# Layer-0 scores in two row halves, two biases added in PSUM by a product, and new slot lists, in a two-layer cross-attention and feed-forward kernel

## The chip, the cores and the metric

The kernel runs on one core of one Trainium2 chip. The metric is device time in microseconds (us), the median of three runs. The engines are named as the profile names them: PE is the matmul engine, PEld its weight loads, DVE, ACT and POOL the vector, scalar and GpSimd engines, SP the engine that issues every DMA.

## The reference

A batch of 8 sequences of 512 rows of width 512 goes through two layers, each a cross-attention and a feed-forward part with a residual sum. The context has 77 rows for each sequence.

```python
x = x + _L0_xattn_ref(_layernorm(x), ctx_1024, mask, ...)   # 16 heads of 32, masked
x = x + _L0_ffn_ref(_layernorm(x), packed_weight, weight_scale, bias)   # rows quantised, ternary weights
x = x + _L1_xattn_ref(_layernorm(x), ctx_1024, Wq, bq, Wk, bk, Wv, bv, Wo, bo)   # 16 heads of 64
x = x + _L1_ffn_ref(_layernorm(x), w_freq_real, w_freq_imag, bias)   # real part of ifft(fft(x) @ w)
```

The last part is one product with a real 512x512 matrix, which the kernel makes once from the spectrum. The two biases of the title are `bo`, added behind the product with `Wo`, and the bias of the last part, which the code calls `bf1`.

## The kernel before

**Stages.** For each sequence b the stages are W (queries of layer 0), X (attention of layer 0 and its feed-forward part, fills `pv` and `f`), Y (queries and attention of layer 1, fills `q` and `pv`) and Z (the product with `Wo`, fill `out`, and the last feed-forward part, fill `f`). Every f32 operand of a product is split into a high and a low f16 half, and a product is three matmuls, high by high, high by low and low by high (`products`, L264 to L266). S is the preparation, which scales and splits the weights once, builds the real matrix and makes all keys and values.

**Units.** The attention of a sequence and a layer is cut into 8 units. A unit of X is 128 query rows by 8 heads. PE writes its scores into two banks (`scores`, L1543 for the mask row and L264 to L266 for the products). DVE takes the maximum of each head (L1382, L1384). Then, for a unit in `HEADWISE`, ACT does eight exponentials, each with its sum accumulated (L1033, L1039). For any other unit DVE subtracts (L1388), ACT does one exponential (L1043) and DVE sums (L1394). DVE inverts the sums (L1397), POOL scales the probabilities (L885), and ACT makes the high half (L1052). The low half is made by POOL (L890) for a unit in `LOW_BY_POOL`, otherwise by DVE (L1402). Last, SP issues a transposing DMA into `prT` (L637), from which PE takes the product with the values.

**Layer norms.** ACT makes the high half `xh` of normalised rows (L1064), ACT or POOL the f32 rows `xn` (L1067, L900), DVE the low half (L1320), and SP issues the transposing DMA (L653).

**Order.** There is no scheduler. Time is cut into slots, 18 to an iteration, and each engine walks through the same list of slots. `FILLS` says which products PE does in a slot, `UNITS` whose scores are due, `APPLY`, `LOWER` and `BIAS` when rows are normalised, lowered and given a bias. Iterations -1, 0, 1 and 7 to 11 have lists of their own (`OWN_...`); iterations 2 to 6 share one. PE writes the scores of the next slot ahead of the fills of this one. A fill takes one of four PSUM banks of `wb`, drained a slot later by ACT and DVE, and the fourth fill after it waits for that bank.

**Biases.** All three residual biases (`bf0`, `bo`, `bf1`) are added on POOL to the residual rows in SBUF (`add_bias`, L911), ahead of the sum of the product that they belong to. That sum waits for them (`biased`).

**Queues.** SP issues DMAs in order, and a wait at its head holds all behind it. In iterations 2 to 6 it issues in slot 4 the store of a finished sequence, the keys of layer 1 (L606) and the values of layer 1 (L626), and in slot 5 the next x.

The products that the change touches are written so:

```python
o = sc[:, U % 2, gg, 0:GK]
pe.matmul(o.rearrange("p (h n) -> p h n", h=4), ones[:, :], mrow[:, :, :].broadcast_to([P, 4, KEYS]), start=True, stop=False)
ins = products(pe, o.rearrange("p (j n) -> p j n", j=4), lambda h: q0T[:, h, g, tok],
               lambda h: k0b[:, :, g, h, :], False, True)
```

Here `g` counts groups of four heads of width 32. They lie on the 128 partitions, and `k0b` is block-diagonal in them: four blocks of 77 columns, each zero outside the 32 partitions of its head.

## Time and profile before

| | |
|---|---|
| median of 3 runs | 1041.44 us (1041.18 to 1041.49) |
| profiled execution | 1037.5 us from the first to the last instruction |
| PE busy | 897.2 us, 86% |
| DVE busy | 835.0 us, 80% |
| ACT busy | 648.9 us, 63% |
| POOL busy | 579.0 us, 56% |
| chain that ended last | PE 36%, DVE 27%, ACT 11%, POOL 10%, DMA 7%, issue 6%, SP's queue 3% |

The span is the profiled execution's own time as the profile has it. The median lies 3.9 us above it: what a launch needs around the first and the last instruction. The busy time of PE includes the time in which a matmul's last columns run through the array, so that it is above what PE spends on columns. The chain is followed back from the last instruction, at each step to what released it.

### The profile page before, as it was taken

The page shows a single profiled execution, that of the slowest core. Times are in us where ns is not written, and L with a number is a line of the kernel's source. Part 1 is how long each engine was busy: PE and PEld are TensorE (multiplying, and loading weights), DVE is VectorE, ACT ScalarE, POOL GpSimd, SP SyncE. Part 2 cuts the span into 40 slices and gives each one's busy share as a digit, 9 for nine tenths or more (in the row PEclk, how much of TensorE's full clock was granted, in tenths as well). Part 3 has the DMA queues.
Part 4 walks back from the last instruction along what each step waited for, and adds up shares of the span by engine and source line. Part 5 has one row for each costly group of instructions (what it writes and reads, how often), then busy time and mean ns, then how long its engine had stood idle before and what let it go on. Part 6 is the DMA issues. An engine that isn't in the chain of part 4 may idle for free.

```text
span 1037.5 us, 17964 instructions
## 1 busy us (share of the span) xinstructions
PE 897.2 (86%) x6236; PEld 495.0 (48%) x6236; DVE 835.0 (80%) x1451; ACT 648.9 (63%) x1808; POOL 579.0 (56%) x588
## 2 busy tenths in 40 slices
PE   0799798978679988998899899989999998799587
PEld 0447574544335544554445445545554454444343
DVE  7997869799887898789978997899788968845724
ACT  2538853676865696669666966796578746525710
POOL 3306664543654678467747774776478636715513
PEclk9999999988889999999999999999999999899989
DMA  8871669594757566847593858485857554622605
GB/s 290 144 174 29 129 137 158 159 226 94 139 85 150 83 127 109 196 74 134 104 201 68 151 99 194 80 146 100 186 95 132 106 132 82 123 41 65 115 8 162
DMA packets 352904, 130.39 MB, mean 126 GB/s; under 512 B 333487, under 2 KB 342640, under 8 KB 349999
## 3 DMA queue, kind: packets, MB, share of 16 engines
q1 hardware_dynamic: 352815, 129.25, 61.0%
q8 instruction: 49, 0.80, 0.3%
q14 instruction: 40, 0.33, 0.1%
HBM read 33.57 MB, written 15.96 MB: 48 GB/s over the span
## 4 chain that ended last, share of the span: by engine, by line
PE 36%; DVE 27%; ACT 11%; POOL 10%; DMA 7%; issue 6%; SPq 3%; ACTq 0%; DVEq 0%; POOLq 0%
PE wb L264 10%; PE wb L265 10%; PE wb L266 10%; ACT pr L1039 5%; DMA prT<-ph 4%; POOL pr L885 3%; DVE xh L1320 3%; PE wb L1581 3%; DVE ph L1402 3%; DVE parts L1117 2%; ACT xh L1064 2%; DVE mx L1382 2%; DVE xr L1336 2%; POOL xr L911 2%; POOL xn L900 2%
## 5 line engine op out<-in xcount | busy, mean ns | idle before, releaser
L885 POOL TENSOR_TENSOR pr<-pr,sm 128x616 f32<-128x616 f32 x128 | 177.8, 1389 | 225.9 <-DVE sm L1397 225.9
L1039 ACT ACTIVATE pr<-scores,bound,factor 128x77 f32<-128x77 f32 x576 | 230.5, 420 | 8.5 <-POOL ph L890 2.1
L264 PE MATMUL wb<-xT,wq_hl 128*128 128x512 f16 (+1 forms) x400 | 151.5, 379 | 15.5 <-DMA xT<-xh 8.2
L265 PE MATMUL wb<-xT,wq_hl 128*128 128x512 f16 (+1 forms) x400 | 151.4, 378 | 0.0
L266 PE MATMUL wb<-xT,wq_hl 128*128 128x512 f16 (+1 forms) x400 | 151.2, 378 | 0.0
L1052 ACT ACTIVATE ph<-pr 128x618 f16<-128x618 f32 x128 | 93.5, 731 | 46.6 <-POOL pr L885 33.2
L1039 ACT ACTIVATION_READ_ACCUMULATOR pr<-scores,bound,factor 128x1 f32 x576 | 119.5, 207 | 0.0
L264 PE MATMUL wb<-wo_hl,qc 128*128 128x512 f16 x276 | 105.6, 383 | 5.5 <-DVE x L1336 3.2
L266 PE MATMUL wb<-wo_hl,qc 128*128 128x512 f16 x276 | 105.6, 383 | 0.0
L265 PE MATMUL wb<-wo_hl,qc 128*128 128x512 f16 x276 | 105.6, 383 | 0.0
L1320 DVE TENSOR_TENSOR xh<-xn,xh 128x1024 f16<-128x1024 f32 x48 | 76.9, 1601 | 22.7 <-ACT xn L1067 9.4
L1581 PE MATMUL wb<-prT,v1b 103*64 103x512 f16 x576 | 73.6, 414 | 20.8 <-DMA prT<-ph 20.8
L1336 DVE SCALAR_TENSOR_TENSOR xr<-wb,factor,xr 128x512 f32<-128x512 f32 x72 | 52.4, 737 | 38.8 <-PE wb L266 38.6
L1402 DVE SCALAR_TENSOR_TENSOR ph<-pr,ph 128x618 f16<-128x618 f32 x72 | 74.9, 1040 | 9.7 <-ACT ph L1052 9.7
L890 POOL TENSOR_TENSOR ph<-pr,ph 128x618 f16<-128x618 f32 x56 | 75.8, 1353 | 5.1 <-ACT ph L1052 5.1
L911 POOL TENSOR_TENSOR xr<-xr,bf_b 128x512 f32<-128x512 f32 x48 | 74.2, 1568 | 7.0 <-ACT xh L1064 6.5
L1064 ACT ACTIVATE xh<-xr,shift,rstd 128x512 f16<-128x512 f32 x72 | 55.9, 812 | 34.3 <-POOL shift L878 30.6
L873 POOL TENSOR_SCALAR rstd<-moments 128x2 f32<-128x2 f32 (+1 forms) x49 | 16.4, 335 | 106.9 <-DVE moments L1291 106.1
L264 PE MATMUL scores<-k1b,qc 128*128 128x154 f16 x224 | 49.6, 240 | 28.6 <-ACT pr L1039 16.8
L990 ACT ACTIVATE qc<-wb,bq_s 128x512 f16<-128x512 f32 x56 | 37.6, 691 | 49.1 <-PE wb L266 49.0
L264 PEld LDWEIGHTS wb<-xT,wq_hl 128*128 128x128 f16 x400 | 39.5, 99 | 60.0 <-issue 12.6
L1283 DVE BATCH_NORM_STATS2 stats<-xr 128x6 f32<-128x512 f32 x96 | 64.6, 689 | 2.5
(232 smaller groups left out, 2443.0 us busy)
## 6 DMA issues: line engine op xcount, KB each, us to landing
xr<-in_x SPq DMA_DIRECT2D x6, 1024.0 KB, 5.9
out_x<-xr SPq DMA_DIRECT2D x5, 1024.0 KB, 5.1
xr<-in_wk SPq DMA_DIRECT2D x3, 1024.0 KB, 6.9
xr<-in_wq SPq DMA_DIRECT2D x3, 1024.0 KB, 10.2
xr<-in_wv SPq DMA_DIRECT2D x3, 1024.0 KB, 5.7
k1b<-scr_k SPq DMA_DIRECT2D x16, 154.0 KB, 4.3
scr_k<-k1b SPq DMA_DIRECT2D x7, 308.0 KB, 5.9
x<-in_x SPq DMA_DIRECT2D x2, 1024.0 KB, 7.3
```

What stands on the lines that cost most here:

```text
L264: pe.matmul(out, lhs(0), rhs(0), start=start, stop=False, **kw)
L265: pe.matmul(out, lhs(0), rhs(1), start=False, stop=False, **kw)
L266: return pe.matmul(out, lhs(1), rhs(0), start=False, stop=stop, **kw)
L885: pool.tensor_tensor(v, v, s, ALU.mult).then_inc(probs_ready, 1)
L890: pool.tensor_tensor(ph[:, U % 2, 1, :, :, 0:CH], pr[U % 3][:, :, 0:GKP].rearrange("p g (c n) -> p g c n", c=3), ph[:, U % 2, 0, :, :, 0:C ...
L911: ins = pool.tensor_tensor(xs(b)[:, t, :], xs(b)[:, t, :], k[bias][:, :], ALU.add)
L1039: ins = act.activation(pr[U % 3][:, h // 4, cols], sc[:, U % 2, h // 4, cols], ACT.Exp, bias=bound[:, U % 2, h:h + 1], scale=k["factor"][: ...
L1052: act.activation(ph[:, U % 2, 0, :, :, 0:CH], pr[U % 3][:, :, 0:GKP].rearrange("p g (c n) -> p g c n", c=3), ACT.Copy, scale=1.0 if (stage ...
L1064: ins = act.activation(xh[:, n % 2, t - pair, 0, :], xs(b)[:, t, :], ACT.Identity, bias=shift[:, j, t:t + 1], scale=rstd[:, j, t:t + 1])
L1320: dve.tensor_tensor(xh[:, n % 2, :, 1, :], xn[:, :, :], xh[:, n % 2, :, 0, :], ALU.subtract).then_inc(ln_lowered, 1)
L1402: dve.scalar_tensor_tensor(out=ph[:, U % 2, 1, :, :, 0:CH], in0=pr[U % 3][:, :, 0:GKP].rearrange("p g (c n) -> p g c n", c=3), scalar=PS, ...
L1581: return pe.matmul(bank[column:column + H1, :], v1b[0:CH, slot, h, g, :], prT[0:CH, :, g // 2, h1, g % 2, c, :], start=start, stop=stop, s ...
```

## The change

It has five parts, and the diff below is cut to them.

1. The scores of a unit of X are formed in two row halves. The matmul array is used as an upper and a lower half of 64 rows each (`tile_position`). Each half holds two heads of every group of four and writes a bank of its own. A unit was 8 matmuls of 308 columns over 128 rows, and is 14 over 64 rows: 2 of 308 columns (the mask) and 12 of 154, taken by turns from the upper and the lower half. Heads are put in another order on the partitions for that (two loads of biases in pieces, two weight splits as two instructions instead of one), and the mask row is loaded twice.
2. `bo` and `bf1` are no longer added on POOL. They are split into three bf16 rows once (`added_row`), and each fill `out` and each fill `f` of Z ends with one more matmul of 512 columns, which adds the row in PSUM. The residual sum no longer waits for POOL. `bf0` stays on POOL.
3. `HEADWISE` gains X 5 (in sequences 2 to 5). `LOW_BY_POOL` has 6 units instead of 7: X 3 comes, X 4 and X 7 go. Sequences 0, 1, 6 and 7 have lists of their own.
4. Slot lists. In the shared list one fill `f` of Z goes from slot 0 to slot 1, the second half of layer norm 2 from slot 6 to 5, and the remaining `bf0` pairs from slots 9 and 15 to 10 and 14. The other iterations have some 40 entries moved by a slot or two.
5. Loads. In the shared iterations SP issues the keys of layer 1 in slot 0 and the values in slot 2 (both in slot 4 before), the store in slot 5 (4 before) directly ahead of the next x, and keys and values of layer 0 a slot earlier. The wait for three bias rows ahead of loading `bo` and `bf1` is gone.

```diff
-FILLS = [[("Z", "f", 0), ("Z", "f", 1), ("Z", "f", 2)],
-         [("Z", "f", 3)],
+FILLS = [[("Z", "f", 0), ("Z", "f", 1)],
+         [("Z", "f", 2), ("Z", "f", 3)],
...
-BIAS = {9: [(3, 0), (1, 0)], 15: [(1, 2)], 16: [(2, 2)], 17: [(3, 2), (2, 0)]}
+BIAS = {14: [(1, 2)], 10: [(1, 0)]}
-HEADWISE = {("X", 0), ("X", 2), ("X", 4), ("X", 6), ("X", 7), ("Y", 1), ("Y", 3), ("Y", 4), ("Y", 6)}
+HEADWISE = {("X", 0), ("X", 2), ("X", 4), ("X", 5), ("X", 6), ("X", 7), ("Y", 1), ("Y", 3), ("Y", 4), ("Y", 6)}
-LOW_BY_POOL = {("X", 1), ("X", 4), ("X", 5), ("X", 6), ("X", 7), ("Y", 0), ("Y", 1)}
+LOW_BY_POOL = {("X", 1), ("X", 3), ("X", 5), ("X", 6), ("Y", 0), ("Y", 1)}
+EACH = {"store": 5, "load k1": 0, "load v1": 2, "load x": 5, "load k0": 7, "load v0": 12}
...
+            def added_row(n):
+                v, o = unsplit[:, n, :], added[:, n, :]
+                pool.wait_ge(added_in, 16 * 2)
+                pool.tensor_scalar(o, v, 1.0, None, ALU.mult).then_inc(row_step, 1)
...
+                if stage == "X":
+                    row_halves = [(r, slice(r * H1, (r + 1) * H1), sc[:, U % 2, r, 0:GK].rearrange("p (j n) -> p j n", j=4)) for r in range(2)]
+                    for r, rows, o in row_halves:
+                        pe.matmul(o, ones[rows, :], mrow[rows, :, :].broadcast_to([H1, 4, KEYS]), start=True, stop=False,
+                                  skip_group_check=True, tile_position=(r * H1, 0))
+                    for gg in range(2):
+                        for h, h1 in ((0, 0), (0, 1), (1, 0)):
+                            for r, rows, o in row_halves:
+                                ins = pe.matmul(o[:, 2 * gg:2 * gg + 2, :], q0T[rows, h, 2 * half + gg, tok], k0b[rows, 2 * r:2 * r + 2, 2 * half + gg, h1, :],
+                                                start=False, stop=gg == 1 and h == 1, skip_group_check=True, tile_position=(r * H1, 0))
...
                 for j in range(ND1):
-                    ins = products(pe, o, lambda h: qc[:, h, j, t * P:(t + 1) * P], lambda h: k["wo"][:, h, j, :],
-                                   j == 0, j == ND1 - 1)
-                ins.then_inc(bank_full, 1)
+                    products(pe, o, lambda h: qc[:, h, j, t * P:(t + 1) * P], lambda h: k["wo"][:, h, j, :], j == 0, False)
+                pe.matmul(o, pick[:, 0, :], added[:, 0, :], start=False, stop=True).then_inc(bank_full, 1)
...
-                    dve.wait_ge(biased, BIASED[2, n - n % 2, b] + 1)
                     add_to(use, f[:, F_OUT:F_OUT + 1])
```

On PE, in the shared list, a unit of X stood so ahead of a fill `f` of Z (`m_hl` is the real matrix, `mrow` the mask row, `k0b` the keys of layer 0):

```order
L1543 MATMUL scores<-mrow,ones 128x308
L264 MATMUL scores<-k0b,q0T 128x308
L265 MATMUL scores<-k0b,q0T 128x308
L266 MATMUL scores<-k0b,q0T 128x308
L1543 MATMUL scores<-mrow,ones 128x308
L264 MATMUL scores<-k0b,q0T 128x308
L265 MATMUL scores<-k0b,q0T 128x308
L266 MATMUL scores<-k0b,q0T 128x308
L264 MATMUL wb<-m_hl,xT 128x512
```

Now, at the end of such a fill and around the product of Y with its values (`v1b`), PE has:

```order
L327 MATMUL wb<-m_hl,xT 128x512
L1776 MATMUL wb<-bo_b,pick 128x512
L1683 MATMUL scores<-mrow,ones 128x308 x2
L1688 MATMUL scores<-k0b,q0T 128x154 x12
L1728 MATMUL wb<-prT,v1b 64x512 x36
```

The unit has six matmuls more, and the fill ends with the row of `bf1` (which lies in the tile `bo_b` now, with `pick` as its weights).

On POOL, before, this stood between the two layers' attention, at the end of a shared iteration:

```order
L885 TENSOR_TENSOR pr<-pr,sm 128x2x308
L900 TENSOR_SCALAR xn<-xr,rstd,shift 128x512 x2
L911 TENSOR_TENSOR x<-x,bf_b 128x512 x2
L885 TENSOR_TENSOR pr<-pr,sm 128x2x308
L911 TENSOR_TENSOR xr<-xr,bo_b 128x512 x2
L885 TENSOR_TENSOR pr<-pr,sm 128x2x308
L900 TENSOR_SCALAR xn<-x,rstd,shift 128x512 x2
L911 TENSOR_TENSOR xr<-xr,bf_b 128x512 x2
L911 TENSOR_TENSOR x<-x,bo_b 128x512 x2
L885 TENSOR_TENSOR pr<-pr,sm 128x2x308
```

Now the same place is:

```order
L1011 TENSOR_TENSOR x<-x,bf_b 128x512 x2
L986 TENSOR_TENSOR pr<-pr,sm 128x2x308
L1001 TENSOR_SCALAR xn<-xr,rstd,shift 128x512 x2
L986 TENSOR_TENSOR pr<-pr,sm 128x2x308 x2
L1001 TENSOR_SCALAR xn<-x,rstd,shift 128x512 x2
L986 TENSOR_TENSOR pr<-pr,sm 128x2x308
```

Three pairs of bias additions are gone from it, and the fourth, of `bf0`, stands ahead of the rows.

On SP, before, in a shared iteration from slot 17 to slot 6:

```order
L637 DMA_TRANSPOSE prT<-ph 128x12x128 x5
L674 DMA out_x<-xr 128x2048
L606 DMA k1b<-scr_k 64x1232 x2
L626 DMA v1b<-scr_v 77x512
L626 DMA v1b<-scr_v 26x512
L626 DMA v1b<-scr_v 51x512
L626 DMA v1b<-scr_v 52x512
L626 DMA v1b<-scr_v 25x512
L626 DMA v1b<-scr_v 77x512
L637 DMA_TRANSPOSE prT<-ph 128x12x128
L664 DMA xr<-in_x 128x2048
L637 DMA_TRANSPOSE prT<-ph 128x12x128
```

And now, over the same slots:

```order
L677 DMA k1b<-scr_k 64x1232 x2
L710 DMA_TRANSPOSE prT<-ph 128x12x128 x2
L697 DMA v1b<-scr_v 77x512
L697 DMA v1b<-scr_v 26x512
L697 DMA v1b<-scr_v 51x512
L697 DMA v1b<-scr_v 52x512
L697 DMA v1b<-scr_v 25x512
L697 DMA v1b<-scr_v 77x512
L710 DMA_TRANSPOSE prT<-ph 128x12x128 x3
L726 DMA_TRANSPOSE xT<-xh 128x16x128
L747 DMA out_x<-xr 128x2048
L737 DMA xr<-in_x 128x2048
```

The eight loads of keys and values no longer stand between two transposes of X in one piece, and the store of one sequence is followed at once by the load of x into the same buffer.

## Rows read from the trace of the kernel before

**Rows 1.** Two periods: length, busy us (count) of PE, PEld, DVE, ACT, POOL; clock, DMA.

```profile
483.17:585.50 102.33, 94.34 (x682) 50.89 (x681) 87.77 (x153) 73.19 (x217) 67.08 (x67) 1.00 0.66 130
585.50:686.54 101.04, 94.56 (x682) 50.44 (x681) 86.56 (x153) 73.17 (x217) 67.10 (x67) 1.00 0.67 130
```

**Rows 2.** PE's waits from 594 to 695 us; total, times, longest.

```profile
PE wb L264 <- DMA xT<-xh: 1.7, 1, 1.7
PE wb L1581 <- DMA prT<-ph: 1.3, 2, 1.0
PE wb L264 <- DVE x L1336: 1.0, 1, 1.0
PE wb L1615 <- DVE qc L1327: 1.0, 1, 1.0
PE scores L264 <- DVE qc L1329: 0.9, 1, 0.9
PE scores L264 <- ACT pr L1039: 0.9, 1, 0.9
```

**Rows 3.** The chain that ended last, in order of time; start, us, what.

```profile
483.17 1.66 POOL pr L885
...
490.54 2.79 POOL xr L911 x2
...
497.33 2.22 DVE xh L1320
...
568.66 2.19 ACT pr L1039 x11
...
585.50 1.66 POOL pr L885
```

**Rows 4.** POOL's timeline from 490 to 504 us; start, length, instruction.

```profile
490.50 3.48 POOL L911 TENSOR_TENSOR xr<-xr,bo_b 128x512 f32<-128x512 f32 x2
...
500.63 3.06 POOL L911 TENSOR_TENSOR xr<-xr,bo_b 128x512 f32<-128x512 f32 x2
```

**Rows 5.** PE's timeline behind a unit of X.

```profile
506.83 0.29 PE L266 MATMUL scores<-k0b,q0T 128*128 128x308 f16 x1
506.96 0.38 PE L264 MATMUL wb<-m_hl,xT 128*128 128x512 f16 x1
507.18 0.38 PE L265 MATMUL wb<-m_hl,xT 128*128 128x512 f16 x1
```

**Rows 6.** PE's timeline: scores of Y, then the first matmuls of 64 columns wide.

```profile
589.98 0.23 PE L265 MATMUL scores<-k1b,qc 128*128 128x154 f16 x1
590.04 0.23 PE L266 MATMUL scores<-k1b,qc 128*128 128x154 f16 x1
590.20 0.62 PE L1581 MATMUL wb<-prT,v1b 103*64 103x512 f16 x4
```

**Rows 7.** PE's timeline: the last matmul of that kind, then a unit of X.

```profile
515.58 0.38 PE L1581 MATMUL wb<-prT,v1b 103*64 103x512 f16 x1
515.89 0.31 PE L1543 MATMUL scores<-mrow,ones 128*128 128x308 bf16 x1
```

**Rows 8.** PE's timeline: a whole fill of that kind.

```profile
511.88 4.08 PE L1581 MATMUL wb<-prT,v1b 103*64 103x512 f16 x36 [1.09 <-DMA prT<-ph]
```

**Rows 9.** The chain in products of 64 columns (X with its values).

```profile
533.42 0.03 PE wb L266
```

**Rows 10.** Groups of instructions by line and shape; busy us, mean ns, idle before.

```profile
L1320 DVE TENSOR_TENSOR xh<-xn,xh 128x1024 f16<-128x1024 f32 x48 | 76.9, 1601 | 22.7 <-ACT xn L1067 9.4 <-POOL xn L900 8.6 <-ACT xh L1064 4.7
L1388 DVE TENSOR_TENSOR pr<-scores,mx 128x616 f32<-128x616 f32 x56 | 44.8, 800 | 1.9
```

**Rows 11.** SP's timeline: issues between two transposes of X.

```profile
523.47 1.86 SPq L606 DMA_DIRECT2D k1b<-scr_k  x2
525.37 2.60 SPq L626 DMA_DIRECT2D v1b<-scr_v  x6
```

**Rows 12.** SP's waits over the span; total, times, longest.

```profile
SPq L724 <- POOL qc L850: 6.9, 1, 6.9
```

More of the change, by code:

```diff
@@ L70, in lag, with headwise, low_by_pool, rows_by_pool @@
+def headwise(stage, u, b):
+    return (stage, u) in OWN_HEADWISE.get(b, HEADWISE)
+def low_by_pool(stage, u, b):
+    return (stage, u) in OWN_LOW.get(b, LOW_BY_POOL)
+def rows_by_pool(j, pair, b):
+    return (j, pair) in OWN_ROWS.get(b, ROWS_BY_POOL)
+class Count:
+    def __init__(self):
+        self.base, self.local = 0, 0
+    def next(self):
+        self.local += 1
+        return self.base + self.local
 def lag(stage, what, n):
@@ L835, in settle, with bias_row @@
                 pool.wait_ge(pool_idle, settled.next())
[L837 removed]
+            def bias_row(name, b, o, f, n, row=0):
                 settle()
@@ L1035, in exp @@
                         act.wait_ge(*probs_lo(U - 3))
-                    act.wait_ge(bounded, sum(1 for v in UNIT if UNIT[v] <= U and v[:2] in HEADWISE))
+                    act.wait_ge(bounded, sum(1 for v in UNIT if UNIT[v] <= U and headwise(*v)))
                     for h in range(8):
@@ L1417, in _ @@
             for g, (i, s) in enumerate(SLOTS):
-                if (i, s) == (-1, 0):
+                if (i, s) == WHEN["DVE maximum WV0"]:
                     maximum("WV0", wv0_in)
+                if (i, s) == WHEN["DVE with bias WV0"]:
                     with_bias("WV0", 1, vb0[0:1, :])
+                if (i, s) == WHEN["DVE split low WK0"]:
                     split_low("WK0")
-                if (i, s) == (-1, 2):
+                if (i, s) == WHEN["DVE maximum WF 0"]:
                     maximum("WF", wf_in, 0, 8)
+                if (i, s) == WHEN["DVE split low WV0"]:
@@ L1424, in _ @@
                     split_low("WV0")
+                if (i, s) == WHEN["DVE rows low first 0"]:
                     rows_low(*FIRST_ROWS[0])
+                if (i, s) == WHEN["DVE with bias WQ0"]:
                     with_bias("WQ0", 1, k["bq0"][:, :])
-                if (i, s) == (-1, 3):
+                if (i, s) == WHEN["DVE maximum WF 1"]:
                     maximum("WF", wf_in, 1, 8)
-                if (i, s) == (-1, 7):
+                if (i, s) == WHEN["DVE ternary"]:
                     ternary()
+                if (i, s) == WHEN["DVE joined maximum WF"]:
@@ L1431, in _ @@
                     joined_maximum("WF", 2)
+                if (i, s) == WHEN["DVE rows low first 1"]:
                     rows_low(*FIRST_ROWS[1])
-                if (i, s) == (-1, 10):
-                    maximum("WK1", wk1_in, 0, 1)
-                if (i, s) == (-1, 11):
+                if (i, s) == WHEN["DVE maximum WK1 0"]:
+                    maximum("WK1", wk1_in[0], 0, 1)
+                if (i, s) == WHEN["DVE split low WQ0"]:
                     split_low("WQ0")
+                if (i, s) == WHEN["DVE mask rows"]:
@@ L1444, in _ @@
+                if (i, s) == WHEN["DVE split low WF 0"]:
                     split_low("WF", 0)
+                if (i, s) == WHEN["DVE split low WF 1"]:
                     split_low("WF", 1)
+                if (i, s) == WHEN["DVE pads"]:
                     pads()
+                if (i, s) == WHEN["DVE spectrum factor"]:
                     spectrum_factor()
+                if (i, s) == WHEN["DVE with bias WK1"]:
                     with_bias("WK1", 2, kb1[:, :])
-                if (i, s) == (0, 4):
+                if (i, s) == WHEN["DVE split low WK1 0"]:
@@ L1459, in _ @@
+                if (i, s) == WHEN["DVE maximum WV1 1"]:
+                    maximum("WV1", wv1_in[1], 1, 1)
+                if (i, s) == WHEN["DVE with bias WV1"]:
+                    with_bias("WV1", 2, k["bf1"][0:1, :], k["bf1"][64:65, :])
+                if (i, s) == WHEN["DVE split low WV1 0"]:
                     split_low("WV1", 0)
+                if (i, s) == WHEN["DVE split low WV1 1"]:
                     split_low("WV1", 1)
-                if (i, s) == (1, 0):
+                if (i, s) == WHEN["DVE maximum WQ1 0"]:
```

402 lines of the change are left out of this document (248 added, 154 removed), and 136 rows, old and new, of tables (OWN_APPLY, OWN_BIAS, OWN_FILLS, OWN_HEADWISE).

## The prediction

> **What bounds the kernel now.** I read the page first, then busy times over one batch, then PE's waits, then the chain, and last the timelines of PE, POOL and SP where the change touches them.
>
> From the third sequence on the trace repeats with a period of about 101.7 us: the chain passes the same POOL instruction at 483.17 and 585.50 [rows 3], and the two periods between such points take 102.33 and 101.04 us [rows 1]. In them PE is busy 94.3 and 94.6 us, DVE 87.8 and 86.6, ACT 73.2, POOL 67.1. PE is nearest to full, but it still stands for 8.0 and 6.5 us in a period. PE's waits name what ended 6.8 us of such standing in one period [rows 2]. Two kinds are to be told apart. 3.3 us lie at the seam between two sequences, where PE waits for the probabilities of Y (`prT`, 1.3) and for banks that DVE drains (L1336 1.0, L1327 1.0). 3.5 us lie in the query products of Y (the transposed rows 1.7, DVE 0.9, ACT 0.9).
>
> The seam is where POOL counts. The chain runs there over scaling probabilities, then bias additions (2.79 us in one piece), then rows, then DVE's `xh` (2.22 us) [rows 3]. POOL does three pairs of `bo` and `bf1` additions in that stretch, 3.48, again 3.48 and 3.06 us [rows 4], while units of Y and X queue behind them for their scaling. DVE is slowed as well: `xh` takes 2.22 us there and 1.60 in the mean [rows 3, 10].
>
> **The change part by part.**
>
> *Row halves.* Matmuls of 308 columns start 0.13 us apart [rows 5], so a unit of X takes 8 x 0.134 = 1.07 us. If the two halves run side by side, a pair costs what one matmul does: 0.13 us for the mask and six times 0.067 us for 154 columns (Y's start 0.06 to 0.07 us apart [rows 6]), 0.53 us in all. The trace has no row halves. It has the array cut the other way: 36 matmuls of 512 columns and half the width take 4.08 us [rows 8], 0.113 each, where a full one takes 0.22 [rows 5], so those do run in pairs. The bounds are therefore 0.53 us (side by side) and 1.07 us (one after the other), and I take 0.53, as the nearest row is of a split array. The saving is 0.54 us a unit.
>
> Cutting the array has a price at both edges. Into the cut, the next matmul starts 0.16 us after one of 154 columns instead of 0.067 [rows 6]; out of it, 0.31 us after one of 512 instead of 0.22 [rows 7]. That is 0.09 us each way and 0.18 to 0.19 a unit, less where two units of X follow each other or PE stands anyway. What remains is 0.35 us a unit, 2.8 us for 8 units, 22 us for 64. The Trainium skill, TensorEngine Tiling (Array Packing), Key Properties, says that a change of the tiling mode drains the engine; the trace agrees, at the 0.09 us above. Were the change of mode free, the sum would be 34 us instead of 22.
>
> A price for each matmul is the other thing that could eat the saving, as a unit has 14 instead of 8. The chain steps through products of 64 columns at 0.03 us each [rows 9], which is 64 columns at 2.4 GHz (the granted clock is 1.00 of it [rows 1]), weight loads included; nothing of that kind is seen, and I set it at nothing. The Trainium skill, the same page, Instruction Overhead, states about 60 cycles of overhead for a matmul; an estimate from that figure is 25 ns x 14 = 0.35 us a unit, which would leave the row halves no gain at all. The rows go against it; it is a rival below.
>
> *Biases in PSUM.* 64 matmuls of 512 columns at 0.22 us are 13.8 us of PE, 1.7 us in a period. They are all on PE's queue, and 48 of them in the stretch where PE is nearly full, so I count them whole. PE's own work then falls by 2.8 - 1.7 = 1.1 us in a period. The array's work is thus nearly a wash, and the matmul for the bias eats most of what the halves give.
>
> What POOL loses is larger: 8 additions in a period, at 1.5 to 1.7 us each [rows 4], 12 to 14 of its 67 us. Most of the three pairs at the seam (10.0 us) falls out of a stretch that the chain goes through. Behind it DVE is next: it is full there too, so that PE's wait cannot shrink by 10 us, only by what it was. I take the 3.3 us at the seam [rows 2] as gone, and the 3.5 us in Y's queries as staying, because ACT, DVE and the transposes end those and the change does not shorten them. Bounds: 0 (DVE simply takes over) and 6.8 us (the whole). The removed waits for `biased` I count at nothing: POOL ends none of PE's waits [rows 2].
>
> *Engine split.* X 5 turns headwise in four sequences. ACT then does 16 instructions for it, 11 of which take 2.19 us [rows 3], so some 3.2 us, less one exponential; ACT has 28 us free in a period [rows 1], so this hides unless the exponentials of X 5 end a wait of PE. DVE loses one subtraction of 0.80 us [rows 10] and a sum of like size, and gains one low half (6 instead of 7 on POOL). Together I set it at 0, with 2 us a period either way as the bound.
>
> *Loads.* Keys and values of layer 1 take SP 1.86 + 2.60 us between two transposes of X [rows 11]; spread over slots 0 and 2 they delay nothing there. Against it, the next x now stands directly behind the store into the same buffer, and waits for it to land with the transposes queued behind. In the old order those 4.5 us of issues covered the store's landing; so the cover moves and is not gained, and X 4 is held in place of X 3. I count 0, with 2 us a period as the bound of a loss.
>
> *First two sequences and the end.* In the preparation SP waited 6.9 us once, ahead of loading `bo` and `bf1` [rows 12]; this goes. Six more small loads at the start, five more POOL instructions for each bias row and a few DVE instructions come. The stretch is bound by DVE and by loads, so I take 3 us of gain there, and 2 us at the end, where POOL's additions go and PE's matmuls come; the bounds are 0 and 12 us for both together.
>
> *Sum.* Six sequences in the steady stretch, each 1.1 + 3.3 = 4.4 us: 26.4. With 3 and 2 it is 31 us. The profiled execution's 1037.5 us become 1006; with the 3.9 us by which the median lies above, 1010 us.
>
> **The rivals.**
>
> *PE's work only.* DVE, full at the seam, takes POOL's place in the chain, and PE stands as long as before. For it speaks that DVE and POOL are loaded in the same stretch; against it, that part of DVE's time there is its own waiting on POOL's traffic (2.22 us for `xh` at the seam, 1.60 in the mean). Then 22 - 13.8 = 8 us remain: 1033 us.
>
> *The whole of PE's standing goes.* The moved slots and loads also close the gaps in Y's queries. Then 1.1 + 6.8 = 7.9 us a period, 47 us over six, with 5 for both ends: 989 us. For it speaks that POOL and SP, which feed those rows and transposes, both have fewer instructions ahead of them; against it, that the chain of rows, transposes and exponentials in that stretch keeps its instructions.
>
> *Halves one after the other: slower.* If a pair takes twice 0.067 us, a unit costs 1.07 us as before plus 0.19 us of switching, and PE does 12 + 13.8 = 26 us more. PE is then the bound all the way, and takes what it gains at the seam (20 us) in return: 1041 + 26 - 20 = 1047 us. The point from which PE has more to do than before is a pair of about 0.09 us: the unit must stay under 1.07 - 0.19 - 0.22 = 0.66 us, less 0.13 for the mask, over six. For it speaks only that no row shows row halves; against it, the pairs of [rows 8].
>
> *A price for each matmul.* If starting 14 matmuls instead of 8 eats the 0.35 us that a unit keeps, 0.025 us for each of the 14, PE does 13.8 us more than before and gains the 20 us at the seam and the 5 at the ends: 1041 + 14 - 25 = 1030 us. The products of 64 columns speak against it, as they leave no room for such a price [rows 9]. This is the overhead that the Trainium skill's page on tiling states.
>
> *Nothing.* Gains at the seam are handed back where SP waits for a store, 2 us a period, and by ACT, 2 us a period: 1041 us.
>
> **How the numbers follow.** A difference of 0.2%, 2 us, is about what a measurement of this kernel can tell from no change. The forecast, from 990 to 1024 us, gets 0.55; PE's work only, 1024 to 1039, 0.17; a price for each matmul, in the same band, 0.03; the whole of the standing and more, under 990, 0.12; nothing, 0.04; slower, 0.09. Faster is the sum of the first four, 0.87. The likeliest is 1010 us. The range from 980 to 1036 leaves out the slower case, no change, and the upper and lower ends of two others, together about 2 in 10.
>
> **What would show it.** In the changed kernel's profile: pairs of matmuls of 154 columns that start together, the next pair 0.067 us on, and a unit of X in about 0.55 us; matmuls of `bo_b` 0.22 us apart; POOL near 53 to 55 us a period; a period of about 97 us, in which PE's waits for `prT` and L1327 at the seam are gone and those in Y's queries stay. The prediction is wrong if pairs start 0.13 us apart, if DVE ends what POOL ended at the seam, or if the exponentials of X 5 or the load of x behind its store show up among PE's waits.

## The result, and the profile after

| | median us | lowest to highest | runs |
|---|---|---|---|
| before, beside it | 1041.31 | 1035.20 to 1041.49 | 4 |
| changed | 1022.84 | 1020.87 to 1024.13 | 4 |

The ratio is 0.9854, with a 95% interval from 0.9833 to 0.9876: 1.5% faster, where 3.0% was forecast. Two later sets of six runs gave 1023.1 and 1022.7 us, ratios 0.9866 [0.9844, 0.9887] and 0.9855 [0.9830, 0.9880]. The medians of the table alone would make 0.982, as three of the four runs before took 1041 us; in the five later sets the kernel before took 1036.6 to 1037.6 us in the median, so the gain is some 14 to 15 us. The profiled execution took 1021.88 us, 1.8 us above its span; the 3.9 us that the forecast added to its span are thus no fixed price.

First the page of the changed kernel: busy time by engine, the chain, and the group that answers to the `xh` row of [rows 10].

```profile
PE 881.5 (86%) x6641; PEld 479.5 (47%) x6684; DVE 820.4 (80%) x1454; ACT 657.0 (64%) x1872; POOL 490.9 (48%) x527
...
PE 55%; DVE 22%; ACT 7%; DMA 6%; issue 5%; POOL 4%; SPq 2%; another core or an unknown queue 0%; ACTq 0%; DVEq 0%; POOLq 0%
...
L1440 DVE TENSOR_TENSOR xh<-xn,xh 128x1024 f16<-128x1024 f32 x48 | 68.4, 1425 | 15.2 <-POOL xn L1001 6.9
```

POOL's share of the chain fell from 10% to 4%, and DVE's `xh` takes 1.43 us in the mean where it took 1.60 [rows 10].

Next, PE's timeline across one unit of X between two products with `m_hl` (columns: start, length, instruction).

```profile
694.15 0.38 PE L327 MATMUL wb<-m_hl,xT 128*128 128x512 f16 x1
694.37 0.38 PE L1776 MATMUL wb<-bo_b,pick 128*128 128x512 bf16 x1
694.68 0.31 PE L1683 MATMUL scores<-mrow,ones 64*128 64x308 bf16 x2
694.82 0.57 PE L1688 MATMUL scores<-k0b,q0T 64*128 64x154 f16 x12
695.32 0.39 PE L325 MATMUL wb<-m_hl,xT 128*128 128x512 f16 x1
```

The bias product stands 0.22 us behind its neighbour. The mask's pair starts 0.31 us behind it instead of 0.22, the twelve score products 0.14 us later, and the next product 0.50 us after those. So the halves run side by side, the change of mode costs 0.09 us each way, and the stretch from the bias product to the next product takes 0.95 us.

Now the same three periods in both kernels, each from the start of Y 4 in sequence 2 to that in sequence 5. The kernel before first: the stretch (length; busy us and count of PE, PEld, DVE, ACT, POOL; clock; DMA), then PE's waits in it.

```profile
471.30:776.00 304.70, 283.40 (x2040) 152.11 (x2040) 262.07 (x457) 219.37 (x649) 201.27 (x202) 1.00 0.67 129
```

```profile
PE wb L264 <- DMA xT<-xh: 5.0, 3, 1.7
PE wb L1615 <- DVE qc L1327: 4.4, 3, 1.7
PE wb L1581 <- DMA prT<-ph: 3.8, 5, 1.1
PE scores L264 <- ACT pr L1039: 2.8, 3, 1.1
PE scores L264 <- DVE qc L1329: 2.6, 3, 0.9
PE wb L264 <- DMA prT<-ph: 1.7, 2, 1.4
PE wb L264 <- DVE x L1336: 1.0, 1, 1.0
```

The same two views of the changed kernel:

```profile
465.10:762.00 296.90, 279.34 (x2193) 146.93 (x2208) 253.08 (x453) 223.94 (x679) 160.02 (x177) 0.99 0.68 133
```

```profile
PE wb L325 <- DMA xT<-xh: 6.3, 3, 2.1
PE wb L1763 <- DVE qc L1447: 3.7, 3, 1.4
PE scores L325 <- DVE qc L1449: 2.6, 3, 0.9
PE scores L325 <- ACT pr L1144: 2.3, 3, 1.4
PE wb L325 <- DVE qc L1447: 1.0, 3, 0.3
PE wb L1728 <- DMA prT<-ph: 0.8, 2, 0.6
```

A period went from 101.6 to 99.0 us, 2.6 less, and POOL from 67.1 to 53.3. Of the waits, those for `prT` fell from 5.5 to 0.8 and those for `x` (L1336) are gone. The wait for DVE's drain of `qc` did not go: 4.4 us before, 3.7 and 1.0 after. The wait for `xT` grew from 5.0 to 6.3. It stands ahead of the first query product of layer 0 (stage W, for a later sequence); the forecast counts it among Y's queries, and the expectations of the runs with idle products call it a product of layer 1. Altogether the named waits fell from 21.3 to 16.7 us, 1.5 a period, where the forecast had 3.3.

A second loss shows in the clock. The stretch from that query product to the next scores, first of the kernel before (third period), then of the changed kernel in its place:

```profile
577.13:579.88 2.75, 2.75 (x13) 1.08 (x13) 2.58 (x8) 2.75 (x15) 0.56 (x1) 1.00 0.91 132
```

```profile
567.87:572.14 4.27, 4.27 (x12) 1.59 (x13) 4.10 (x12) 3.31 (x15) 0.71 (x2) 0.60 0.69 143
```

and PE's timeline of the changed kernel into it:

```profile
560.34 0.38 PE L327 MATMUL wb<-xT,wq_hl 128*128 128x512 f16 x1
...
567.87 0.38 PE L325 MATMUL wb<-xT,wq_hl 128*128 128x512 f16 x1 [2.13 <-DMA xT<-xh]
```

PE stands for 2.13 us where it stood for 1.67. The twelve products behind it fall from 2.4 to 1.2 GHz (0.42 us from one start at 568.42 to the next at 568.84 instead of 0.22), and take 4.27 instead of 2.75 us. The Trainium skill, TensorE: Matmul & The Clock Gate, HAM oscillation, describes such a case with longer waits: a wait for a transfer lets the array idle, and the work behind it starts at the low clock. The trace shows the same order of events, with the 0.60 above, at a wait of 2.13 us. From Y 4 to Y 5, the stretch that holds wait and products, PE's timeline gives 6.25, 6.27, 6.25, 6.25 and 6.05 us in the sequences 1 to 5 before, and 8.17, 8.24, 8.24, 6.66 and 5.69 after. Three of five periods lose 1.5 us there by the clock alone.

SP's waits show why PE stands there at all. The row at 560.34 is the last matmul of Y's queries. It reads `xT`, the buffer of transposed rows, and W's product reads the same buffer; SP waits until PE is done with it before it loads it anew. This is SP's wait for PE, first before (557 to 580 us), then after (545 to 572 us):

```profile
SPq L645 <- PE wb L266: 8.5, 1, 8.5
```

```profile
SPq L718 <- PE wb L327: 8.7, 1, 8.7
```

and PE before, to set beside 560.34 and 567.87:

```profile
569.67 0.38 PE L266 MATMUL wb<-xT,wq_hl 128*128 128x512 f16 x1
...
577.13 0.38 PE L264 MATMUL wb<-xT,wq_hl 128*128 128x512 f16 x1 [1.67 <-DMA xT<-xh]
```

From the start of Y's last query matmul to that of W's first it is 7.46 us before and 7.53 after. In the sequences 1 to 5 it is 7.46 to 7.48 before and 7.48 to 7.55 after. SP issues the first of two transposed loads 0.45 us into it, and the second lands 4.9 us after its own issue. DVE is through with these rows 0.5 to 1.2 us before PE is done with `xT`, so that the rows are not what the loads wait for. The whole is a turn-around of one buffer, which the change leaves as it was. PE stands three times in it: for ACT's exponentials, for a drain of `qc` and for `xT`, 0.85, 0.86 and 1.67 us before, 0.47, 0.86 and 2.13 after. That is 3.4 and 3.5 us in all. The wait for `xT` grew because the one for ACT ahead of it shrank.

Where the gain came in, by the start of X 4 in each sequence on PE's timeline (us; runs by their names below):

| | seq. 2 | 3 | 4 | 5 | 6 | 7 | end |
|---|---|---|---|---|---|---|---|
| before | 312.7 | 414.2 | 515.9 | 618.1 | 719.1 | 820.5 | 1037.5 |
| changed | 310.2 | 409.7 | 508.5 | 608.0 | 705.7 | 804.1 | 1020.1 |
| difference | -2.5 | -4.5 | -7.4 | -10.1 | -13.4 | -16.4 | -17.4 |
| e1, full rows | 310.6 | 412.0 | 513.1 | 613.1 | 714.2 | 815.1 | 1033.2 |
| e2, no product | 310.3 | 408.6 | 507.2 | 603.8 | 702.0 | 798.8 | 1011.8 |
| e3, clock held | 310.5 | 409.4 | 507.0 | 604.7 | 702.3 | 801.6 | 1017.2 |

The first two sequences gave 2.5 us, five periods 13.9 (2.8 each), and the rest of the kernel 1.0. The rows are of one execution each, and that of the kernel before is a longer one of its kind: its span is 1037.5 us, and 1035.2 in the median of the 17 runs beside a0.

### The profile page after: what moved, and what is told of

Its sections match the earlier page's. It is cut to its first block, busy times and chain, and to the rows that moved or that the text cites. A ratio compares the mean times of both kernels' runs of the same rounds, so it can differ in the third digit from the quotient of the medians.

```text
span 1020.1 us, 18749 instructions
## 1 busy us (share of the span) xinstructions
PE 881.5 (86%) x6641; PEld 479.5 (47%) x6684; DVE 820.4 (80%) x1454; ACT 657.0 (64%) x1872; POOL 490.9 (48%) x527
## 4 chain that ended last, share of the span: by engine, by line
PE 55%; DVE 22%; ACT 7%; DMA 6%; issue 5%; POOL 4%; SPq 2%; another core or an unknown queue 0%; ACTq 0%; DVEq 0%; POOLq 0%
PE wb L325 16%; PE wb L327 15%; PE wb L326 15%; DMA xT<-xh 3%; PE wb L1728 3%; DVE parts L1225 2%; ACT pr L1144 2%; DMA prT<-ph 2%; DVE ph L1520 2%; POOL pr L986 1%; DVE xh L1440 1%; DVE qc L1447 1%; ACT xh L1169 1%; DVE mx L1500 1%; DVE sm L1512 1%
## 5 line engine op out<-in xcount | busy, mean ns | idle before, releaser
L986 POOL TENSOR_TENSOR pr<-pr,sm 128x616 f32<-128x616 f32 x128 | 180.4, 1409 | 297.8 <-DVE sm L1515 297.8
L1144 ACT ACTIVATE pr<-scores,bound,factor 128x77 f32<-128x77 f32 x608 | 242.8, 418 | 7.0
L325 PE MATMUL wb<-xT,wq_hl 128*128 128x512 f16 (+1 forms) x400 | 154.4, 386 | 21.3 <-DMA xT<-xh 13.3
L326 PE MATMUL wb<-xT,wq_hl 128*128 128x512 f16 (+1 forms) x400 | 154.1, 385 | 0.0
L327 PE MATMUL wb<-xT,wq_hl 128*128 128x512 f16 (+1 forms) x400 | 153.8, 384 | 0.0
L1144 ACT ACTIVATION_READ_ACCUMULATOR pr<-scores,bound,factor 128x1 f32 x608 | 125.9, 207 | 0.0
L325 PE MATMUL wb<-wo_hl,qc 128*128 128x512 f16 x276 | 105.4, 382 | 9.5 <-DVE qc L1447 4.5
L1728 PE MATMUL wb<-prT,v1b 103*64 103x512 f16 x576 | 70.6, 401 | 16.5 <-DMA prT<-ph 13.4
L1440 DVE TENSOR_TENSOR xh<-xn,xh 128x1024 f16<-128x1024 f32 x48 | 68.4, 1425 | 15.2 <-POOL xn L1001 6.9
L974 POOL TENSOR_SCALAR rstd<-moments 128x2 f32<-128x2 f32 (+1 forms) x49 | 20.0, 408 | 122.3 <-DVE moments L1411 121.9
L325 PEld LDWEIGHTS wb<-xT,wq_hl 128*128 128x128 f16 x400 | 39.9, 100 | 68.5 <-issue 19.3
L325 PE MATMUL scores<-k1b,qc 128*128 128x154 f16 x224 | 49.8, 240 | 25.0 <-ACT pr L1144 11.3
L991 POOL TENSOR_TENSOR ph<-pr,ph 128x618 f16<-128x618 f32 x47 | 64.7, 1377 | 3.2 <-ACT ph L1157 3.2
L327 PEld LDWEIGHTS wb<-xT,wq_hl 128*128 128x128 f16 x400 | 40.0, 100 | 48.4 <-issue 5.2
```

The costliest lines, as they stand in the source:

```text
L325: pe.matmul(out, lhs(0), rhs(0), start=start, stop=False, **kw)
L326: pe.matmul(out, lhs(0), rhs(1), start=False, stop=False, **kw)
L327: return pe.matmul(out, lhs(1), rhs(0), start=False, stop=stop, **kw)
L986: pool.tensor_tensor(v, v, s, ALU.mult).then_inc(probs_ready, 1)
L991: pool.tensor_tensor(ph[:, U % 2, 1, :, :, 0:CH], pr[U % 3][:, :, 0:GKP].rearrange("p g (c n) -> p g c n", c=3), ph[:, U % 2, 0, :, :, 0:C ...
L1144: ins = act.activation(pr[U % 3][:, h // 4, cols], sc[:, U % 2, h // 4, cols], ACT.Exp, bias=bound[:, U % 2, h:h + 1], scale=k["factor"][: ...
```

## The experiments

The theory to test (A): PE's own work was sized rightly, and what is missing lies in waits and in the clock behind them. Its rivals: PE's work was mis-sized (B), or the engine split or the loads cost it (C). Each set of kernels ran beside the kernel before on one chip, five chips in all. The changed kernel ran again beside e1 to e3 (a0) and beside e11 (a1); the others are read by their ratio to the kernel before, and against a0 or a1 only across chips. What was not undone by itself are the moved slots and the new `LOW_BY_POOL`.

**Yardstick.** 

> The changed kernel once more, so that the next three have their own yardstick on the same chip. Every theory expects 1021 to 1024 us, 0.983 to 0.988 of the kernel before.

 Measured: 1023.1 us, 0.9866 [0.9844, 0.9887].

**e1, no row halves.**

```diff
-pe.matmul(o, ones[rows, :], mrow[rows, :, :]..., tile_position=(r * H1, 0))
+pe.matmul(o, ones[:, :], mrow[:, :, :]...)
-... q0T[rows, h, 2 * half + gg, tok], k0b[rows, 2 * r:2 * r + 2, 2 * half + gg, h1, :], ..., tile_position=(r * H1, 0))
+... q0T[:, h, 2 * half + gg, tok], k0b[:, 2 * r:2 * r + 2, 2 * half + gg, h1, :], ...)
```

> The changed kernel without row halves: the scores of layer 1 over all 128 rows in 12 products of 154 columns and 2 of 308 for the mask (the mask's addend counts double, nothing else changes). Theory A (PE's own work was sized rightly, the missing gain lies in its waits): a unit of X goes from 0.73 us with its changes of mode to 2 x 0.13 + 12 x 0.067 = 1.06 us, 0.33 us more, 21 us over 64 units; where PE waits anyway some is absorbed, so 1035 to 1044 us, and pairs no longer start together. Theory B (the halves are worth less than the rows say, and that is where the gain went): 1022 to 1030 us.

Measured: 1034.82 us, 0.9971 [0.9957, 0.9984], so the halves are worth 11.7 us. PE's timeline of this kernel:

```profile
591.03 0.44 PE L1683 MATMUL scores<-mrow,ones 128*128 128x308 bf16 x2
591.31 0.98 PE L1688 MATMUL scores<-k0b,q0T 128*128 128x154 f16 x12
```

Now the mask takes 0.28 us from start to start instead of 0.14. Where PE doesn't wait, a unit takes 1.30 us from the product ahead of it to the one behind it, and 0.96 with halves: 0.34 us saved, 0.35 forecast. Of 64 x 0.34 = 22 us half reaches the time. PE's waits over the same three periods show where some of the rest goes, in the one row for the `qc` drain that they have:

```profile
PE wb L1763 <- DVE qc L1447: 1.3, 3, 0.5
```

PE waits 1.3 us for the `qc` drain here and 4.7 in the changed kernel. A unit of X stands between the products whose bank is drained and the next fill; where it is shorter, PE waits for the drain instead, 1.1 us a period. The clock blurs the sum: in these two traces it fell behind the wait for `xT` twice in e1 and four times in a0, 1.5 us each. B is out as to the halves: they are worth on PE what was said.

**e2, no bias product.**

```diff
-pe.matmul(o, pick[:, 0, :], added[:, 0, :], start=False, stop=True).then_inc(bank_full, 1)
+ins.then_inc(bank_full, 1)
...
```

The fill `f` of Z is cut alike.

> The changed kernel without the product that adds a bias: the 64 matmuls are left out, and with them bo and bf1 in the output. Theory A: each takes 0.22 us on PE's queue, 48 of them where PE is nearly full, so 10 to 14 us less, 1009 to 1013 us. Theory B (the products cost more than their 0.22 us, through weights or a change of type, and ate the missing 12 us): 25 us less, below 1003 us. If DVE rather than PE bounds the stretch: less than 5 us less, above 1018 us.

Measured: 1013.8 us, 0.9770 [0.9746, 0.9793]: 9.3 us less, two thirds of 13.8 and just under A's range. The products cost what they show, not more.

**e3, the clock held.**

```diff
 o = take(use)
+if stage == "W" and m == 0 and 2 <= b:
+    for _ in range(8):
+        pe.matmul(o, w[:, 0, 0, 0:P], w[:, 0, 0, 0:4 * P], start=True, stop=True)
```

> The changed kernel with eight idle matmuls of 512 columns (1.7 us) ahead of the wait for the transposed rows in the first query product of layer 1, from the third sequence on; they write a bank that the real product overwrites. Theory A: PE stands there 2.2 us, and in three of the periods its clock falls to half for the 12 matmuls behind, which then take 4.3 instead of 2.8 us; kept busy, it stays at 1.00, so 1.5 us less in each of three periods and 3 to 6 us less in all, 1017 to 1020 us. Rival: the fall of the clock is hidden, as DVE and ACT set the pace there, or idle matmuls delay the real ones: 1022 to 1025 us, or more.

Measured: 1019.39 us, 0.9827 [0.9805, 0.9848]. That is 3.7 us below the changed kernel on the same chip, and no run of it (at most 1020.51) is as slow as the fastest of those (1021.32). A later set of five, on a chip where the changed kernel did not run, gave 1019.71, 0.9836 [0.9818, 0.9855]. The timeline in that place, and its window:

```profile
564.15 1.89 PE L1660 MATMUL wb<-wq_hl 128*128 128x512 f16 x8
566.42 0.38 PE L325 MATMUL wb<-xT,wq_hl 128*128 128x512 f16 x1 [0.38 <-DMA xT<-xh]
```

```profile
566.42:569.13 2.71, 2.71 (x12) 1.08 (x12) 2.54 (x9) 2.71 (x15) 0.12 (x1) 1.00 0.59 122
```

The idle products fill the wait, the clock stays at 1.00, and the real ones take 2.71 us. The clock stays up there in all 30 such places in the six traces with these idle products (e3 twice, e9, e9b, e10, e12; sequences 1 to 5). The three periods are 97.7, 97.6 and 97.6 us long, near the 97 of the forecast. Of the theory this part is shown. It is also the version that beats both kernels.

**e4, X 5 as before; e5, loads as before.**

```diff
-HEADWISE = {("X", 0), ("X", 2), ("X", 4), ("X", 5), ("X", 6), ...
+HEADWISE = {("X", 0), ("X", 2), ("X", 4), ("X", 6), ...
```

```diff
-EACH = {"store": 5, "load k1": 0, "load v1": 2, "load x": 5, "load k0": 7, "load v0": 12}
+EACH = {"store": 4, "load k1": 4, "load v1": 4, "load x": 5, "load k0": 8, "load v0": 13}
```

> The changed kernel with X 5 no longer headwise in the four steady sequences, as before the change: 8 exponentials of ACT become one, and DVE gets a subtraction and a sum back, 0.8 us each. Theory A (that term was rightly set at nothing): 1021 to 1025 us. Theory C (the split of X 5 cost what is missing, 2 us a period): 1014 to 1018 us. If DVE is the bound around X 5 it is the other way, 1.6 us more in each of four sequences: 1027 to 1030 us.

> The changed kernel with the store and the loads of a steady sequence in the slots in which they stood before the change. Theory A (that term was rightly set at nothing): 1021 to 1025 us. Theory C (the load of x behind its store cost what is missing, up to 2 us a period): 1011 to 1017 us. If the new order is worth something: 1027 us and above.

Measured: 1022.94 us, 0.9862 [0.9824, 0.9900], and 1023.43 us, 0.9862 [0.9829, 0.9896]. Neither moves the time; C is out as to X 5 and the loads.

**e6, the kernel before without POOL's additions.**

```diff
-BIAS = {9: [(3, 0), (1, 0)], 15: [(1, 2)], 16: [(2, 2)], 17: [(3, 2), (2, 0)]}
+BIAS = {9: [(1, 0)], 15: [(1, 2)]}
-dve.wait_ge(biased, BIASED[2, n - n % 2, b] + 1)
-dve.wait_ge(biased, BIASED[3, n - n % 2, b] + 1)
...
```

The lists of the other iterations lose the same entries.

> The kernel before, without POOL's additions of bo and bf1 and DVE's waits for them; both biases are left out of the output, the matmuls stay as they were. It measures the second term of the sum, the wait at the seam, by itself. The forecast (3.3 us a period go, six times): 20 us less than before. Theory A (DVE ends the waits that POOL ended, about 2 us a period go): 10 to 14 us less. If POOL had nothing to do with it: within 3 us of before.

Measured: 1028.97 us against 1037.56, 0.9910 [0.9875, 0.9945]: 8.6 us, below A's 10 to 14 and less than half of the 20 forecast. PE's waits, from Y 4 of sequence 2 to that of sequence 5:

```profile
PE wb L261 <- DMA xT<-xh: 6.4, 3, 3.1
PE scores L261 <- DVE qc L1326: 3.5, 4, 0.9
PE wb L1610 <- DVE qc L1324: 3.2, 3, 1.9
PE scores L261 <- ACT pr L1036: 2.3, 3, 0.9
PE wb L1576 <- DMA prT<-ph: 1.0, 1, 1.0
PE wb L261 <- DMA prT<-ph: 0.3, 1, 0.3
```

The named waits fall from 21.3 to 16.7 us, as in the changed kernel: `prT` and L1336 go, most of the `qc` drain stays, `xT` grows. The three periods are 98.9, 102.0 and 99.1 us long. In the second the wait for `xT` is 3.1 us, and the clock falls behind it.

**e10, e6 with the clock held** (the edit of e3 on e6). 

> The kernel before without POOL's additions of bo and bf1 (both left out of the output), and with eight idle matmuls ahead of the query product of layer 1 from the third sequence on. Without them that kernel gained 8.6 us instead of the 20 that the forecast put on the seam, and fell to half clock in two of the periods (5 and 3.5 us long). Theory A (part of the gain at the seam is lost again to the clock): 2 to 4 us less, 1025 to 1027 us on a chip where the kernel before takes 1037.5. Rival (the gain was never there): 1028 to 1030 us.

 Measured: 1026.46 us, 0.9890 [0.9867, 0.9913], 2.5 less than e6 on an equal kernel before. That is A's size, but the two intervals overlap, and the traces do not bear it out: the clock stays at 1.00 in e10's steady stretch, yet its three periods are 99.1, 101.7 and 99.0 us, 99.9 in the mean where e6 has 100.0. So neither the long second period nor the 2.5 us is shown to be the clock's. PE's wait for the drain of Y's products is as long as in the kernel before:

```profile
PE wb L1613 <- DVE qc L1324: 4.6, 3, 1.8
```

In this run POOL's additions are worth 11 us, not 20.

**e7, less for DVE at the seam.**

```diff
+n = 1 if stage == "Y" and u in (6, 7) and 1 <= b <= 6 else CH
-dve.scalar_tensor_tensor(out=ph[:, U % 2, 1, :, :, 0:CH], ...
+dve.scalar_tensor_tensor(out=ph[:, U % 2, 1, :, :, 0:n], ...
```

> The changed kernel with two pieces of DVE's work at the seam made tiny: the low halves of the probabilities of Y 6 and Y 7 (0.75 to 0.8 us each) are computed for one column in a chunk, in the sequences 1 to 6; the rest of these low halves is left as the buffer holds it. Theory A (DVE sets the pace at the seam now): the drains of Y's last banks stand up to 0.8 us earlier, and PE's wait of 1.3 us for the first shrinks, 0.7 to 1.3 us in each of six sequences, so 4 to 8 us less than the changed kernel, 1015 to 1019 us. Rival (PE's own work or the rows sets it): less than 2 us, 1021 to 1024 us.

Measured: 1021.05 us, 0.9843 [0.9811, 0.9874], 2 us below the yardstick's 1023.1 on another chip, and the wait that it was aimed at hasn't moved:

```profile
PE wb L1764 <- DVE qc L1447: 3.6, 3, 1.3
```

That decides nothing on DVE's load, as the two low halves that were cut run behind this drain. The one ahead of it, Y 5's, is as long as before; DVE's rows of this run, between which the drain begins (586.08):

```profile
585.36 0.81 DVE L1521 SCALAR_TENSOR_TENSOR ph<-pr,ph 128x618 f16<-128x618 f32 x1
...
591.63 0.14 DVE L1521 SCALAR_TENSOR_TENSOR ph<-pr,ph 128x6 f16<-128x6 f32 x1
```

ACT and DVE of the changed kernel show what the wait is made of (start, length):

```profile
586.48 2.07 ACT L1095 ACTIVATE qc<-wb 128x512 f16<-128x512 f32 x4
```

```profile
586.64 0.81 DVE L1520 SCALAR_TENSOR_TENSOR ph<-pr,ph 128x618 f16<-128x618 f32 x1
587.36 2.48 DVE L1447 SCALAR_TENSOR_TENSOR qc<-wb,qc 128x512 f16<-128x512 f32 x4
```

PE's four products end near 586.5 and fill all four banks at once. ACT's high half of the first takes about 0.6 us. DVE's low half begins at 587.36, some 0.3 us later than that would allow, as the low half of Y 5 stands ahead of it, and PE goes on at 588.33. It is a turn-around over two engines, with a unit of X (0.55 us) as its only cover. e8 was put up on this reading.

**e8, the four products in two slots; e9, the same with the idle matmuls of e3 and e9b.**

```diff
-[("Y", "pv", 0), ("Y", "pv", 1), ("Y", "pv", 2), ("Y", "pv", 3)],
-[("X", "f", 2), ("X", "f", 3)]]
+[("Y", "pv", 0), ("Y", "pv", 1)],
+[("Y", "pv", 2), ("Y", "pv", 3), ("X", "f", 2), ("X", "f", 3)]]
```

> The changed kernel with the first four products of Y's probabilities and values in two slots, two and two, with a unit's scores between them (steady sequences alone). After the run before this one, theory A is changed: the 1.3 us wait for DVE's drain at the seam is no load of DVE but a turn-around, since four products fill all four banks at once and the next fill waits for ACT's high and DVE's low half of the first, 0.7 and 0.75 us. Split, the first two banks are drained while the other two fill: 1.1 to 1.3 us less in each of five seams, 1016 to 1019 us. Rival (the chain over ACT and DVE sets the pace, and PE waits a little later): 1021 to 1024 us.

> The changed kernel with the split of the run before, the idle matmuls ahead of the query product of layer 1 from the second sequence on, and idle matmuls ahead of the last values product of the first and of the last sequence (16 and 24), where PE waits 4.4 and 6.4 us and then runs at half clock. If the parts add up: 1023 less 4 for the clock in the steady stretch, less 5 for the split, less 3 for the ends: 1010 to 1013 us. If the split is worth nothing: 1016 to 1018 us.

Measured: 1046.17 us, 1.0078 [1.0052, 1.0105], and 1047.66 us, 1.0100 [1.0078, 1.0122]. The first drain is hidden, but PE's waits over three periods of e8 show the second pair's drain coming far later: a fill waits six times for DVE's drain (L325 on L1447), 10.3 us in all and 3.3 at the longest, where the changed kernel has 1.0 us in that row. The split moves two drains a slot down in ACT's and DVE's order, so it changes more than the turn-around and decides nothing about it.

**e9b, idle matmuls as in e3, in the second sequence and at both ends too.**

```diff
+if pair == 4 and b in (0, B - 1):
+    for _ in range(24 if b else 16):
+        pe.matmul(o, k["wq0"][:, 0, 0, 0:P], k["wq0"][:, 0, 0, 0:4 * P], start=True, stop=True)
```

> The same without the split: idle matmuls alone, ahead of the query products and of the two values products. Theory A: 1019.4 us as with the first idle matmuls alone, less 1 to 1.5 us at either end and 1 us in the second sequence, so 1015 to 1018 us. If the ends are bound by the exponentials and not by PE: 1019 to 1020 us.

Measured: 1024.62 us, 0.9868 [0.9847, 0.9890], 5 us slower than e3 on another chip. The timeline at the end:

```profile
967.61 7.03 PE L1725 MATMUL wb<-wq_hl 128*128 128x512 f16 x24 [3.71 <-DVE qc L1447]
```

The idle products write a bank, that bank came free only 3.7 us into the wait, and by then they ran at the low clock themselves and pushed the real ones back. Not all of the 5 us comes from them. In the traces e9b is 2.9 us behind e3 at 150 us, ahead of its first idle product (153.4), and why is open. Across the 16 idle products of the first sequence the distance grows from 3.4 to 4.9 us, and across the 24 of the last from 3.6 (at 958.50) to 5.7 (at the end), so these cost 1.5 and 2.1. A better place at the ends wasn't tried.

**Yardstick for the next, on its chip.** 

> The changed kernel once more, the yardstick on this chip: 1021 to 1024 us.

 Measured: 1022.7 us, 0.9855 [0.9830, 0.9880].

**e11, the drain itself shortened.**

```diff
+w = 32 if n < 2 and 1 <= b <= 5 else S
-hi_part(use, qc[:, 0, n, :], func=ACT.Copy, scale=1.0 / PS)
+hi_part(use, qc[:, 0, n, 0:w], width=w, func=ACT.Copy, scale=1.0 / PS)
-lo_part(use, qc[:, 1, n, :], qc[:, 0, n, :])
+lo_part(use, qc[:, 1, n, 0:w], qc[:, 0, n, 0:w])
```

> The changed kernel with the drains of Y's first two products of probabilities and values cut from 512 to 32 columns, ACT's high half and DVE's low half alike, in the sequences 1 to 5; what the other columns of these two blocks hold is left as it was. Turn-around theory: PE's wait at the seam is ACT's 0.7 and DVE's 0.75 us for the first bank, less the unit of scores between; both fall to some 0.2, so the wait of 1.2 to 1.3 us goes to 0.3 or less, and 3 to 5 us go over five seams, 1018 to 1020 us. Rival (DVE or POOL holds it up by other work): the wait stays above 0.8 us and the time within 2 us, 1021 to 1024 us.

Measured: 1022.64 us, 0.9862 [0.9831, 0.9892]: no change against 1022.7. Of the waits over three periods:

```profile
PE wb L1765 <- DVE qc L1448: 0.9, 2, 0.4
```

The wait falls from 3.0 us (in the yardstick's own trace) to 0.9, as the turn-around theory says; its time doesn't follow. The wait for `xT` grows from 6.4 to 7.1, and Y 4 to Y 5 takes 8.2 us or more in four periods of this run and in three of the yardstick's: the clock fell once more.

**e12, e11 with the clock held; e3 again as its yardstick.** 

> The changed kernel with eight idle matmuls ahead of the query product of layer 1, once more, the yardstick for the next run: 1018.5 to 1020.5 us.

> The same idle matmuls together with the drains of Y's first two products of probabilities and values cut to 32 columns in the sequences 1 to 5 (the other columns of these blocks are left as they were). If the clock swallowed what the shorter drains gave: 0.6 us in each of five periods come out now, 1016 to 1017.5 us. If the chain of rows over ACT, DVE and SP sets the period behind Y's queries: the wait ahead of that query product takes it, and the time stays at 1018.5 to 1020.5 us.

Measured: 1019.71 us, 0.9836 [0.9818, 0.9855], and 1016.56 us, 0.9811 [0.9790, 0.9832]. The medians differ by 3.1 us and the profiled spans by 1.9 (1016.7 and 1014.8); the intervals overlap a little, so the size is uncertain. The same edit that was worth nothing gives about 2 to 3 us once the clock stays up (a steady period is 97.3 us instead of 97.7), which points to the clock as what swallowed it.

## Why the prediction was half right

**Right.** The halves run side by side and the unit with its changes of mode saves 0.34 us (0.35 forecast); a pair behind the mask takes no longer for there being fourteen matmuls, which ends the rival of a price for each. The Trainium skill, TensorEngine Tiling (Array Packing), Instruction Overhead, states about 60 cycles of overhead for each matmul, and beside it that one column takes as long as 60. Read as an addition, as in that rival, it doesn't fit the trace, with twelve products of 154 columns in 0.50 us, drain included; read as a least time, which 154 columns exceed, the trace does not contradict it. The bias product takes 0.22 us; POOL fell to 53 us a period; engine split and loads, set at nothing, are nothing (e4, e5). The first two sequences gave 2.5 us of 3. The 3.5 us that it puts in Y's queries stayed, as forecast (3.4 before, 3.5 after), though not for the reason given: ACT, DVE and the transposes end these waits, but PE's own last read of `xT` starts the stretch that holds them.

**The step that failed** is "I take the 3.3 us at the seam [rows 2] as gone", 20 of the 31 us. Taken alone it is worth 8.6 us (e6), or 11 (e10). In the changed kernel the waits for `prT`, for `x` and for the drain of Y's products fell from 10.9 to 5.5 us in three periods, 1.8 a period. Those for `prT` and `x` went, as forecast. Two things were wrong:

First, the wait for L1327, 1.0 of the 3.3, was put down to POOL's additions. Without them it stays: 4.4 us in three periods before, 3.2 in e6, 4.6 in e10. DVE ends it, which is one of the forecast's own signs of being wrong. Before, DVE begins the drain behind other work of its own, a low half that takes 1.11 us here and 1.45 a period later, where the changed kernel has 0.81:

```profile
594.69 1.11 DVE L1402 SCALAR_TENSOR_TENSOR ph<-pr,ph 128x618 f16<-128x618 f32 x1 [0.21 <-ACT ph L1052]
595.72 1.87 DVE L1327 SCALAR_TENSOR_TENSOR qc<-wb,qc 128x512 f16<-128x512 f32 x3
```

That is 1.2 us behind ACT's start on the first bank (594.56), and 2.3 a period later; in the changed kernel it is 0.9 and 1.3. With full rows (e1) the changed kernel waits only 1.3 us in three periods for this drain, under a unit of the same length as before; which of the moved slots and splits did that no run separates. The halves put it back to 4.7, since the unit of X that covered part of it is 0.5 us shorter. The mistake was to read a wait at the seam as the chain's wait at the seam without asking what each releaser needed.

Second, the price of a longer wait isn't the wait alone, and the sum has no term for it. Around W's first product the three waits keep their sum, but the last of them grew from 1.7 to 2.1 us, and behind it the clock fell in three of four periods, 1.5 us each time. It stayed up in every period of the kernel before. e3 shows that this was lost and can be had back, 3.7 us; e12 points the same way; e10 does not show it.

**Sizes that follow.** Of the 14 us by which the traced gain of 17.4 falls short of the 31, 8 lie in the five periods (13.9 instead of 22), 5.4 behind them and 0.5 ahead of them. With the clock held a period is 97.6 us, within 0.4 of what the sum makes of 101.6 less 4.4. The agreement is partly luck: with the idle products counted as standing, e3's named waits are 2.1 us a period less than before instead of 3.3, and PE's net gain of 1.0 (8 x 0.34 less 1.7) doesn't account for the rest; some 1 us a period lies in gaps too small for the view of waits, which no run here assigns. The sixth sequence and the end were mis-sized: 4.4 and 2 in the forecast, they gave 1.0. From X 4 of sequence 7 on, e1 takes 2.1 us longer than the changed kernel and e2 3.0 us less: halves and bias products cancel there. Long waits for exponentials (2.3 and 3.7 us near 865 and 870) and for `prT` (6.2 near 969) stand in that part, and before it has the same (2.3, 4.1 and 5.6).

The measured time lies in the band that got 0.55, at its upper edge, and that is luck in part, since the largest term failed. Of the rivals, PE's work only (1033) lies 10 us from the measured time and the forecast 13. Its mechanism, that PE stands as long as before, holds for one of the three waits at the seam. A price for each matmul (1030) is nearest by number, and its mechanism is out (e1).

## What to carry over

Before counting a wait as gone, ask for each what it needs and not only where it stands: a drain of full banks has a length of its own, and shortening the work that covers it only uncovers it. Ask also who frees the buffer that a wait is for: where it is the waiting engine's own earlier work, as with `xT`, the stretch between keeps its length, and what is saved in it is waited at its end. Where TensorE stands about 2 us at such a place, look at the granted clock behind it; a few idle products into a bank that is free already, and that are over before the data lands, kept it up here.
